# Two steps in one VectorE operation: relation addition, query multiplication, row sum and target one-hot in a graph attention kernel

## The edit

In both passes the relation addition (pass 0 alone), the query multiplication and the sum by head are issued once for two neighbouring steps (an even step and the odd one after it), in the odd step's slot. A pair that would lie across the border of two batches of 11 is done as two single steps: of 220 steps, 200 go in 100 pairs and 20 singly. The target one-hot is built for two steps in every even step's slot (110 operations), in a ring of 4 in place of 3. The two query banks of PSUM become one tensor that the pair's operation reads across; the relation's two banks now hold two steps each. The scores S get a layout in which the two halves are innermost. Semaphores still count steps.

```diff
-HOTA = 3
+HOTA = 4
...
-        S = sb("S", [128, 2, 2, H, G], FP)
+        S = sb("S", [128, 2, H, G, 2], FP)
...
-        psQ = [ctx.enter_context(nc.psum_tensor(f"{L}psQ{s}", [128, 512], FP)) for s in range(2)]
+        psQ = ctx.enter_context(nc.psum_tensor(L + "psQ", [128, 2, 512], FP))
...
+        def relation_part(j, n):
+
+            at = (j % 2) * 2 * DK
+            return psR[(j // 2) % 2][:, at:at + n * 2 * DK].rearrange("p (f e) -> p f e", e=DK)
+
+        def in_pair(j):
+
+            return j % G != 0 if j % 2 else j % G != G - 1
...
             def relation(j):
                 pe.wait_ge(hot_ready, j // 2 + 1)
-                if j >= 2:
-                    pe.wait_ge(key_ready, j - 1)
+                if j >= 4:
+                    pe.wait_ge(key_ready, 2 * (j // 2) - 2)
...
+            def add_relation(j, n):
+                keys = by_head(key_part(j, n))
+                gathers(j, n)
+                dve.wait_ge(relation_ready, 2 * (j // 2) + 2)
+                nc.vector.tensor_tensor(keys, keys, relation_part(j, n).unsqueeze(2).to_broadcast([128, 2 * n, H, DK]),
+                                        ALU.add).then_inc(key_ready, n)
+
+            def multiply(j, n):
+                keys = key_part(j, n)
                 if layer == 0:
-                    dve.wait_ge(key_ready, j + 1)
+                    dve.wait_ge(key_ready, j + n)
                 else:
-                    dve.wait_ge(gathered[j % KVRING], 32 * (j // KVRING + 1))
-                dve.wait_ge(query_ready, j + 1)
-                nc.vector.tensor_tensor(keys, keys, psQ[j % 2][:, :].rearrange("p (f d) -> p f d", f=2), ALU.mult) \
-                    .then_inc(prod_ready, 1)
+                    gathers(j, n)
+                dve.wait_ge(query_ready, j + n)
+                nc.vector.tensor_tensor(keys, keys, psQ[:, j % 2:j % 2 + n, :].rearrange("p s (f d) -> p (s f) d", f=2),
+                                        ALU.mult).then_inc(prod_ready, n)
+
+            def reduce(j, n):
+                dve.wait_ge(prod_ready, j + n)
+                nc.vector.reduce_sum(S[:, (j // G) % 2, :, j % G:j % G + n, :].rearrange("p h k f -> p (k f) h"),
+                                     by_head(key_part(j, n)), axis=AX.X).then_inc(score_ready, n)
...
             def hot_sum(j):
+
                 if j >= HOTA:
-                    dve.wait_ge(sum_ready, j - HOTA + 1)
-                nc.vector.tensor_tensor(hota[:, j % HOTA, :, :],
-                                        g.iota[:, :].unsqueeze(1).to_broadcast([128, 2, PE_ROWS]),
-                                        g.ecol[:, j, :].unsqueeze(2).to_broadcast([128, 2, PE_ROWS]),
-                                        ALU.is_equal).then_inc(hota_ready, 1)
+                    dve.wait_ge(sum_ready, j - HOTA + 2)
+                nc.vector.tensor_tensor(hota[:, j % HOTA:j % HOTA + 2, :, :].rearrange("p s f n -> p (s f) n"),
+                                        g.iota[:, :].unsqueeze(1).to_broadcast([128, 4, PE_ROWS]),
+                                        g.ecol[:, j:j + 2, :].rearrange("p s f -> p (s f)").unsqueeze(2)
+                                        .to_broadcast([128, 4, PE_ROWS]), ALU.is_equal).then_inc(hota_ready, 1)
...
                 j, w, a = at_slot(k, SCORE), at_slot(k, WEIGH), at_slot(k, ACC)
-                if j is not None and layer == 0:
-                    add_relation(j)
+                n = 0
+                if j is not None:
+                    n = (2 if j % 2 else 0) if in_pair(j) else 1
+                if n and layer == 0:
+                    add_relation(j + 1 - n, n)
                 if w is not None:
                     if w >= DRAIN:
                         weigh_late(w)
-                    hot_sum(w)
-                if j is not None:
-                    multiply(j)
+                    if w % 2 == 0:
+                        hot_sum(w)
+                if n:
+                    multiply(j + 1 - n, n)
...
-                if j is not None:
-                    reduce(j)
+                if n:
+                    reduce(j + 1 - n, n)
```

More of the change, by code:

```diff
@@ L1160, in edge_phase, with key_part @@
         acc2 = flat(g.acc_ends[0:PE_ROWS, :, :])
-        def key_part(j):
-            return kv[:, j % KVRING, :, 0:D]
+        def key_part(j, n):
+            return kv[:, j % KVRING:j % KVRING + n, :, 0:D].rearrange("p s f d -> p (s f) d")
         def by_head(ap):
             return ap.rearrange("p f (h e) -> p f h e", h=H)
+        def relation_part(j, n):
[3 more added lines that the diff above has]
+            return j % G != 0 if j % 2 else j % G != G - 1
         @block.gpsimd
@@ L1270, in relation @@
                 pe.wait_ge(hot_ready, j // 2 + 1)
-                if j >= 2:
-                    pe.wait_ge(key_ready, j - 1)
+                if j >= 4:
+                    pe.wait_ge(key_ready, 2 * (j // 2) - 2)
                 for f in range(2):
                     cols = slice(EW + f * 128, EW + f * 128 + 128)
-                    out = psR[j % 2][:, f * DK:(f + 1) * DK]
+                    out = relation_part(j, 1)[:, f, :]
                     nc.tensor.matmul(out, hot[:, (j // 2) % HOTP, j % 2, cols], rel[:, :], start=True, stop=False)
@@ L1286, in look_up @@
                     for n in range(3):
-                        ins = nc.tensor.matmul(psQ[j % 2][:, f * D:(f + 1) * D],
+                        ins = nc.tensor.matmul(psQ[:, j % 2, f * D:(f + 1) * D],
                                                hot[0:P, (j // 2) % HOTP, j % 2, f * 128:f * 128 + 128],
@@ L1300, in _ @@
                         ins = nc.tensor.transpose(psS[0:KROWS, f * 128:(f + 1) * 128],
-                                                  S[:, b % 2, f, :, :].rearrange("p h k -> p (h k)"), g.eye(128))
+                                                  S[:, b % 2, :, :, f].rearrange("p h k -> p (h k)"), g.eye(128))
                     ins.then_inc(rows_ready, 1)
@@ L1320, in _ @@
                 if j is not None:
-                    pe.wait_ge(hota_ready, j + 1)
+                    pe.wait_ge(hota_ready, j // 2 + 1)
                     pe.wait_ge(weighted, j + 1)
@@ L1366, in one_hot @@
                                         ALU.is_equal).then_inc(hot_ready, 1)
-            def add_relation(j):
-                keys = by_head(key_part(j))
-                dve.wait_ge(gathered[j % KVRING], 32 * (j // KVRING + 1))
[L1371 to L1374, removed]
@@ L1376, in multiply, with gathers @@
-            def multiply(j):
-                keys = key_part(j)
+            def gathers(j, n):
+                for i in range(j, j + n):
+                    dve.wait_ge(gathered[i % KVRING], 32 * (i // KVRING + 1))
+            def add_relation(j, n):
[4 more added lines that the diff above has]
+                                        ALU.add).then_inc(key_ready, n)
@@ L1413, in hide @@
                 dve.wait_ge(score_ready, (b + 1) * G)
-                s = S[:, b % 2, :, :, :]
-                nc.vector.tensor_tensor(s, s, g.ncol[:, b * G:(b + 1) * G, :].rearrange("p k f -> p f k")
-                                        .unsqueeze(2).to_broadcast([128, 2, H, G]), ALU.add).then_inc(masked, 1)
+                s = S[:, b % 2, :, :, :].rearrange("p h k f -> p h (k f)")
+                nc.vector.tensor_tensor(s, s, g.ncol[:, b * G:(b + 1) * G, :].rearrange("p k f -> p (k f)")
+                                        .unsqueeze(1).to_broadcast([128, H, 2 * G]), ALU.add).then_inc(masked, 1)
             def max_forward(b):
```

## The program it belongs to

```python
# layer 0, per edge
mod_k = K[src] + 0.2 * rel_w[edge_relations][:, None, :]
scores = jnp.einsum('ehd,ehd->eh', Q[dst], mod_k) / D ** 0.5
seg_max = jax.ops.segment_max(scores, dst, num_segments=N)
ex = jnp.exp(scores - seg_max[dst])
denom = jax.ops.segment_sum(ex, dst, num_segments=N)
w = ex / denom[dst]
agg = jax.ops.segment_sum(w[:, :, None] * V[src], dst, num_segments=N)
...
# layer 1, per edge: keys and values by (relation, source), softmax over (target, relation)
att = (q[edge_dst] * key_e).sum(-1) * rel_pri[edge_type] / jnp.sqrt(jnp.float32(dk))
...
w = ex / denom[seg]
hsum = jax.ops.segment_sum(w[:, :, None] * val_e, seg, num_segments=S)
```

## Baseline

| what | value |
|---|---|
| time, median of 3 runs | 2405.79 us (2405.70 to 2405.86) |
| profiled execution: its own time, its span | 2396.69 us, 2394.9 us |
| VectorE busy over the span | 1693.3 us (71%) |
| GpSimd busy | 1412.1 us (59%) |
| ScalarE busy | 1230.2 us (51%) |
| TensorE matmul busy | 1553.0 us (65%) |
| query look-up matmuls, 6 per step, 440 steps of both passes | 408.7 us busy |
| sum matmuls, 4 recorded per step, 440 steps | 498.7 us busy |

### Its profile

How to read it: one execution, slowest core, us unless ns; L and a number is a source line. 1 busy time by engine, 2 the same in 40 slices (tenths; PEclk the granted TensorE clock), 3 DMA queues, 4 the chain that set the end, 5 groups by cost and what they waited for, 6 DMA issues and landing times. The chain is left out here.

```text
span 2394.9 us, 34465 instructions
## 1 busy us (share of the span) xinstructions
PE 1553.0 (65%) x7665; PEld 1001.6 (42%) x7665; DVE 1693.3 (71%) x3752; ACT 1230.2 (51%) x4349; POOL 1412.1 (59%) x1526
## 2 busy tenths in 40 slices
PE   0076777777877774222499998057677777673475
PEld 0033455555555553222255554034454444442353
DVE  4654899999999997145433333369889989894465
ACT  0032377887778875011122222029889989892121
POOL 0024777777777762466577775077777777740244
PEclk9998699999999997666699999569999999996687
DMA  3134899999999991441133333389989989852200
GB/s 108 39 129 138 230 216 215 234 214 212 212 222 221 205 216 48 144 116 43 39 122 122 121 122 123 116 241 231 226 231 229 226 222 220 225 135 102 92 22 33
DMA packets 190639, 380.94 MB, mean 159 GB/s; under 512 B 52890, under 2 KB 107766, under 8 KB 187072
## 3 DMA queue, kind: packets, MB, share of 16 engines
q0 software_dynamic: 83936, 233.00, 41.2%
q1 hardware_dynamic: 103384, 142.60, 19.1%
q10 hardware_dynamic: 3130, 3.20, 0.4%
HBM read 310.87 MB, written 68.61 MB: 158 GB/s over the span
## 5 line engine op out<-in xcount | busy, mean ns | idle before, releaser
L1174 POOL DMA_INDIRECT g_kv<-kv,idx x880 | 873.4, 992 | 335.9 <-issue 246.5
L1236 ACT ACTIVATE g_kv<-g_kv,g_W 128x64 f32<-128x64 f32 x3408 | 864.5, 334 | 113.1 <-DVE g_W L1461 103.0
L1328 PE MATMUL g_psA<-g_kv,g_hota 128*127 128x257 f32 x1760 | 498.7, 409 | 63.7 <-DVE g_hota L1400 45.3
L1287 PE MATMUL g_psQ<-Qs,g_hot 125*128 x2640 | 408.7, 293 | 162.7 <-DVE g_kv L1383 118.1
L142 POOL DMA_INDIRECT moved<-word_cols,to_cols x392 | 386.1, 985 | 148.4 <-issue 128.0
L1328 PEld LDWEIGHTS g_psA<-g_kv,g_hota 128*127 128x127 f32 x1760 | 317.7, 201 | 136.7 <-DVE g_hota L1400 74.1
L1287 PEld LDWEIGHTS g_psQ<-Qs,g_hot 125*128 125x128 bf16 x2640 | 240.6, 102 | 289.8 <-issue 233.1
L1383 DVE TENSOR_TENSOR g_kv<-g_kv,g_psQ 128x512 f32<-128x512 f32 x440 | 299.2, 680 | 29.3 <-DMA g_kv<-kv,idx 26.1
L1388 DVE TENSOR_REDUCE g_S<-g_kv 128x8 f32<-128x512 f32 x440 | 299.0, 680 | 1.1
L1409 DVE TENSOR_TENSOR acc<-acc,g_psA 127x257 f32 x440 | 182.7, 415 | 47.1 <-ACT g_ends L1255 34.8
L2101 PE MATMUL t_psM<-t_W,t_hm 128*125 128x384 f32 x600 | 209.6, 500 | 0.0
(11 more groups left out here) (336 smaller groups left out, 1764.7 us busy)
## 6 DMA issues: line engine op xcount, KB each, us to landing
g_meta<-meta SPq DMA_DIRECT2D x330, 128.0 KB
kv<-acc SPq DMA_DIRECT2D x25, 1500.0 KB
g_kv<-kv,idx POOLq DMA_INDIRECT x880
sums<-g_ends SPq DMA_DIRECT2D x440, 2.0 KB
moved<-word_cols,to_cols POOLq DMA_INDIRECT x392
kv<-p_qkv SPq DMA_DIRECT2D x25, 250.0 KB
joint<-y_zero SPq DMA_DIRECT2D x1, 3137.2 KB
X<-in_x_dram ACTq DMA_DIRECT2D x1, 3125.0 KB
```

Source lines behind the costliest of these rows:

```text
L1174: nc.gpsimd.indirect_dma_start(out=kv[:, j % KVRING, f, 0:2 * D], out_offset=None, in_=table[0:rows_in, :], in_offset=bass.IndirectOffsetO ...
L1236: ins = nc.scalar.activation(rows, rows, ACT.Copy, scale=W[:, (j // G) % 2, f, h, j % G:j % G + 1])
L1287: ins = nc.tensor.matmul(psQ[j % 2][:, f * D:(f + 1) * D], hot[0:P, (j // 2) % HOTP, j % 2, f * 128:f * 128 + 128], Q2[:, bass.ds(t * (3 * ...
L1328: ins = nc.tensor.matmul(psA[j % SUMS][0:PE_ROWS, 0:SUMW], hota[:, j % HOTA, f, :], kv[:, j % KVRING, f, D:D + SUMW], start=(f == 0), stop ...
```

## Forecast, written ahead of the run

It took VectorE as the limit in pass 0, VectorE and ScalarE together in pass 1; of 48 us saved, 19 and 8 us, together 27 us, would come off 2405.8 us, giving 2379 us, range 2360 to 2398 us.

## Timing with the edit

New time over old: 1.020, so slower.

The changed kernel took 2455.07 us (median of 4 runs, 2444.43 to 2458.20) against 2405.74 us before on the same chip: a ratio of 1.020 (95% interval 1.0168 to 1.0233), so it is slower by 2.0%, 49 us. The profiled execution took 2456.98 us, its span is 2455.2 us, 60.3 us longer than the span before. The 11 us between the two differences come in the main from the kernel before, whose profiled execution (2396.69 us) was faster than each of its four timed runs.

A forecast was written before the change was run, and what follows sets the result against it.

The forecast's parts named there:

- 27 us of VectorE's saved time: Both passes: the part of the 48 us saving counted as reaching the end, 19 us in pass 0 and 8 us in pass 1.
- way to slower: Query banks: pair's multiplication frees both late, costing 0.3 us in each of 200 pairs; about 2418 us, slower's chance 0.09.
- VectorE sets the pace of pass 0: Pass 0: VectorE, busy 98.9 of 100 us, is the limit; 19 us of gain counted there.
- the 48 us of saved operations: VectorE in both passes: 410 operations fewer in pass 0 give 27 us, 310 fewer in pass 1 give 21 us.
- The fixed part of an operation: VectorE: each operation has a fixed part of about 0.07 us, given back for each operation saved.
- GpSimd's room: GpSimd's gathers can follow a faster consumer by about 38 us in pass 0 and 18 us in pass 1, no more.

## Looking back

### Why the prediction was wrong

**The main cause.** TensorE looks up the query rows of a step into one of two PSUM banks, the query banks, and VectorE's multiplication reads them from there. The kernel became slower because the multiplication of a pair keeps both banks until its end: TensorE can't look up a step of the next pair until then, falls behind, and VectorE waits for it in its turn. With the multiplication alone issued as two operations again, and all else of the change left in, 41 us of the 49 us that the changed kernel lost on the same chip (2477.8 us against 2428.3 us before) came back (2436.5 us). With four query banks in pass 1 alone, the wide multiplication kept, the kernel took 2454.1 us, and pass 1 fell from 653.2 to 636.0 us (one profile each; pass 0, the same code in both, differed by 8.6 us). Of those 41 us some 8 may lie ahead of pass 0, where the changed kernel started the pass at 235 us in both of its profiles and the other kernels at 226 to 233 us; in the result's trace DMA traffic of 12 to 49 GB/s goes on for 6 us behind the last store of the projected rows, and its cause was not looked for.

The Trainium skill, page "PSUM — Partial Sum Buffer", section "PSUM bank collisions raise a hardware error", says that TensorE and VectorE may not be in the same bank on the same partitions at once, and that to guard by whole bank is the simple way to keep them apart. No run here shows what a breach does; the kernel keeps to it by its waits.

**The step that failed.** The forecast took 27 us of VectorE's saved time for the kernel's gain and put the late release of the two banks at nothing in its sum; it stood beside it as a way to slower with a chance of 0.09. Measured: VectorE's saved time is worth about a quarter of itself here, and taking the late release out gave 41 us back.

**VectorE sets the pace of pass 0.** The prediction took 98.9 us of 100 busy as the limit and gave pass 0 a gain of 19 us. A busy engine need not be worth its busy time. With the one-hot of the kernel before cut short (the matrix by which TensorE sums the rows of a target, built by VectorE), VectorE was busy 97 us less and the kernel gained only 24 us, a quarter (15 to 36 us by the interval). VectorE's waits for loads of the edges' data (meta) rose from 2.6 to 41.5 us in pass 0 and its waits for ScalarE from 23.0 to 62.3 us in pass 1. At that rate the 48 us of saved operations are worth about 12 us, an estimate, not the 27 us of the sum. With only row sum and one-hot wide, 420 operations fewer, the kernel was not faster at all (ratio 1.0027).

**The fixed part of an operation.** The idea held, that each operation saved gives back a small fixed part: 0.07 us was read from two starts, and the wide multiplication takes 1.14 us to the next start against 2 x 0.59 us, so 0.05 us was saved. The size did not: 48 us were forecast, and VectorE's busy time fell by 31.6 us, 19.2 us in pass 1 (21 forecast) but only 12.3 us in pass 0 (27 forecast). The Trainium skill, page "VectorE: DVE Perf Modes", section on the TRN2 errata, gives (N + 151) / 0.96 ns for an fp32 addition and 691 ns as its time for 512 elements; for 1024 elements the formula gives 1224 ns, an estimate. The trace has 0.68 and 1.22 us and agrees. By these durations an operation has a fixed part of 0.14 us, by the starts one of 0.05 us: when operations stand in a row, most of it lies under the next.

**A term that was left out.** This is where pass 0 lost its saving. The one-hot stood between the addition and the multiplication that needs it; in the odd slot nothing stands there any more. The start of the multiplication lies 1.31 us behind that of the addition in place of about 1.13 us. Over 100 pairs that is 18 us of the 27 us counted on in pass 0. Putting the one-hot back between them did not repair it, since that lengthened the loop from multiplication over look-up, sum, relation rows and addition to the next multiplication by 0.42 us a pair: 2491.0 us, the highest time of all.

**The way to slower.** The prediction did name the cause that came true: the pair's multiplication frees both banks at once and late. It set 3.0 us of TensorE work against 2.7 us of VectorE's in pass 1, allowed 0.3 us a pair, 60 us in all, and came to 2418 us. That price was not too small: the multiplication alone put back gave 41 us, 0.2 us in each of 200 pairs. What made 2418 us too low is that the whole 48 us of saving stood against it, when with the late release taken out the kernel was still 8 us above the kernel before. The working was done for pass 1 and for a mean slot, when pass 0 lost more (29 us, against 24 us in pass 1). What it left out:
- In pass 0 the odd step's relation rows stand behind look-up and sum in TensorE's order, so not only the next multiplication waits but the next addition, 1.31 us ahead of it. That makes a loop of 5.28 us, as long as two steps before.
- In a batch's slots VectorE's scans stand between two multiplications, and TensorE mostly stands for 2.4 to 3.0 us, in five batches of pass 0 for 4.4 us.
- After one of these waits, 2.82 us long, the granted clock fell (0.67 in the mean over the next 5.2 us), the sum took 1.92 us in place of 1.03 us, and VectorE waited for transposes. Behind most of the others the sum took 1.3 to 2.1 us too.

Over pass 0, VectorE's waits for TensorE grew from 1.5 us to 43 us, over pass 1 from 1.8 us to 64 us. With 12.3 us less busy time in pass 0, and 19.2 us less in pass 1 where 16 us of waits for ScalarE went too (30.2 to 14.5 us), that makes about +29 and +27 us; +29 and +24 us were measured.

**GpSimd's room** (33 and 15 us of waits for a free slot) was taken as a bound on a gain, and no gain came to reach it.

**What stays open.** Why the kernels without the late release (row sum and one-hot wide, the rest narrow; or the multiplication alone narrow) end 0.3 to 0.4% above the kernel before, in place of a little below it. The row sum of the pair still comes a slot late for the even step, and TensorE's granted clock is lower in them: over the whole execution 0.856 to 0.868 and 0.852 to 0.860, against 0.861 to 0.874 and 0.863 to 0.872 in the kernel before on the same chips. No profile of the kernel before on those chips was there to set beside them.

### What to carry to other kernels

Before two steps are put into one operation, count the buffers that it reads: an operation twice as wide holds twice as many until its end, so a ring of two is no ring any more, and its producer stops. Either give it twice the buffers or leave that one operation narrow. And when an operation moves, write down the ring of waits that it stands in, producer and clock included, for the busiest slot and not for the mean one; and test by a cheap cut what time taken off the busy engine is worth before counting on it.

### What the runs showed of the hardware

- After a stand of 2.82 us TensorE's granted clock, 1.00 before, was 0.67 in the mean of the next 5.2 us; four fp32 sum matmuls took 1.92 us there and 1.03 us elsewhere. In the changed kernel between 300 and 900 us, waits of TensorE for the multiplication of 0.9 to 1.34 us left the sum behind them at 1.03 us every time. Seven waits of 2.45 or 2.46 us left it there four times and made it 1.30 to 1.53 us three times, so the length of the wait alone doesn't tell. Five waits of 4.36 us made it 2.08 us each.
- On VectorE an fp32 operation on 512 elements lasts 0.68 us and the next starts after 0.59 us; on 1024 elements it is 1.22 and 1.14 us. A multiplication right behind the addition whose result it reads started 1.31 us after it.
- The same kernel differs between chips: 2405.7 us (2402.7 to 2405.9) on one, 2427.6 us (2417.4 to 2445.8) and 2428.3 us (2412.5 to 2434.1) on two others, while the ratio of the changed kernel to it was the same, 1.020 and 1.021.
